# Local attention scores: two masks first, then products over four array tiles in turn

## The edit

Both banks of a tile are taken and given their masks first. Then for each pair of heads the products go to bank s0 (rows 0 to 63 of the array) and to bank s1 (rows 64 to 127), in each to both halves of the output partitions. Bank s0 is signalled full after its last product, which is now the third from the end of the 16. Number, size and values of the matmuls are the same.

```diff
+                        score_banks = []
                         for h in range(2):
                             b = take_bank(pe, f"s{h}", q, m)
                             pe.matmul(b[:, :].rearrange("p (c k) -> p c k", c=PAIRS), ident16[:, :],
                                       first_mask if t == 0 else window_mask, start=True, stop=True, skip_group_check=True)
-                            r = slice(64 * h, 64 * h + 64)
-                            for c in range(PAIRS):
+                            score_banks.append(b)
+
+                        for c in range(PAIRS):
+                            for h in range(2):
+                                r = slice(64 * h, 64 * h + 64)
                                 for win in range(2):
                                     k0 = m % K_SLOTS * P + win * WINDOW
-                                    mm = pe.matmul(b[64 * win:64 * win + 64, c * P:(c + 1) * P], q.qT[r, c, win * 64:win * 64 + 64],
+                                    mm = pe.matmul(score_banks[h][64 * win:64 * win + 64, c * P:(c + 1) * P],
+                                                   q.qT[r, c, win * 64:win * 64 + 64],
                                                    q.kT[r, c, k0:k0 + 2 * WINDOW], start=False, stop=True,
                                                    skip_group_check=True)
-                            filled(mm, f"s{h}", q, m)
+                                if c == PAIRS - 1:
+                                    filled(mm, f"s{h}", q, m)
```

## What the kernel has to compute

```python
q = l2norm(q) * qs
k = l2norm(k) * ksc
q, k = rotary_xpos(q, k)
...
# 8 heads of 64, windows of 64 tokens; a query sees its own window and the one before
sim = jnp.einsum('bhwid,bhwjd->bhwij', bq, bk)
mask = (i < j) | (i > j + WINDOW) | (j == -1)
sim = jnp.where(mask, -jnp.finfo(sim.dtype).max, sim)
attn = jax.nn.softmax(sim, axis=-1)
out = jnp.einsum('bhwij,bhwjd->bhwid', attn, bv)
```

## The kernel as it stood

| | before |
|---|---|
| median time | 1723.7 us |
| span of the profiled execution | 1722.9 us |
| PE busy | 1518.9 us, 88% |
| weight loads (PEld) | 1252.4 us, 73% |
| DVE busy | 1371.9 us, 80% |
| ACT busy | 1142.3 us, 66% |
| POOL busy | 1003.0 us, 58% |
| score products, L505, PE | 4096 records, 279.2 us busy |
| granted TensorE clock | full or near full in nearly all slices |

### Its profile

The page is one execution under the profiler, slowest core; times in us unless marked ns, Lnnn a source line. Parts: engine busy times, 40 slices in busy tenths (PEclk is TensorE's granted clock), DMA queues, the critical chain, the costliest instruction groups (busy, mean ns, idle before and its releaser), DMA issues.

```text
span 1722.9 us, 39904 instructions
## 1 busy us (share of the span) xinstructions
PE 1518.9 (88%) x14960; PEld 1252.4 (73%) x14960; DVE 1371.9 (80%) x3182; ACT 1142.3 (66%) x3677; POOL 1003.0 (58%) x513
## 2 busy tenths in 40 slices
PE   2899999987979999999748999999779899999996
PEld 1687878775767787878536878787657677878774
DVE  6988888854898989897359988888459998888953
ACT  2687777763448777777327787877543577878772
POOL 3877676731067757575138767676211787676740
PEclk9899999998989999999869999999999899999998
DMA  4111011100011101111111111111000111011101
GB/s 144 34 26 38 20 38 26 38 14 7 1 25 26 44 17 37 25 36 23 25 51 26 39 35 23 33 31 30 10 7 4 29 32 38 20 38 26 38 14 31
DMA packets 64306, 51.66 MB, mean 30 GB/s; under 512 B 39024, under 2 KB 47600, under 8 KB 64112
## 3 DMA queue, kind: packets, MB, share of 16 engines
q1 hardware_dynamic: 63248, 47.95, 12.0%
q10 hardware_dynamic: 864, 1.12, 0.2%
HBM read 7.11 MB, written 2.10 MB: 5 GB/s over the span
## 4 chain that ended last, share of the span: by engine, by line
DVE 37%; PE 25%; ACT 23%; issue 7%; DMA 2%; POOL 2%; SPq 2%; ACTq 0%; DVEq 0%; POOLq 0%
ACT probs L672 18%; DVE rope_b L804 9%; DVE rope_a L799 8%; PE bank L564 5%; DVE norm L811 4%; DVE oT L835 3%; PE bank L489 3%; PE bank L505 2%; DVE neg_max L827 2%; DVE norm L814 2%; PE bank L554 2%; PE bank L607 2%; ACT pT L679 2%; PE bank L589 2%; PE bank L514 2%
## 5 line engine op out<-in xcount | busy, mean ns | idle before, releaser
L672 ACT ACTIVATE probs<-bank,neg_max 128x128 f32<-128x128 f32 x1024 | 358.3, 401 | 138.8 <-DVE neg_max L827 138.8
L950 POOL TENSOR_TENSOR probs<-probs,inv_sum 128x1024 f32<-128x1024 f32 x128 | 251.1, 1981 | 304.3 <-DVE inv_sum L832 304.3
L946 POOL TENSOR_TENSOR inv_norm<-norm,minus_half 128x16 f32<-128x16 f32 x128 | 369.9, 2904 | 45.2 <-DVE norm L814 40.3
L941 POOL TENSOR_TENSOR rope_a<-rope_a,rope_b 128x1024 f32<-128x1024 f32 x128 | 304.8, 2381 | 88.7 <-DVE rope_b L804 81.3
L505 PE MATMUL bank<-kT,qT 64*64 64x128 f32 x4096 | 279.2, 275 | 0.0
L505 PEld LDWEIGHTS bank<-kT,qT 64*64 64x64 f32 x4096 | 217.3, 133 | 63.6 <-issue 63.6
L672 ACT ACTIVATION_READ_ACCUMULATOR probs<-bank,neg_max 128x1 f32 x1024 | 247.7, 242 | 0.0
L827 DVE TENSOR_REDUCE neg_max<-bank 128x4 f32<-128x512 f32 x256 | 166.5, 686 | 62.5 <-PE bank L505 60.6
L480 PE MATMUL bank<-wqkv_lo,hT_hi 128*128 128x512 f32 x384 | 167.9, 437 | 43.8 <-issue 24.8
L804 DVE TENSOR_TENSOR rope_b<-bank,sin_t 128x256 f32<-128x256 f32 x512 | 189.4, 409 | 0.0
L649 ACT ACTIVATE squares<-bank 128x512 f32<-128x512 f32 x256 | 152.8, 685 | 42.3 <-PE bank L482 41.3
(11 more groups left out here) (116 smaller groups left out, 3056.5 us busy)
## 6 DMA issues: line engine op xcount, KB each, us to landing
v_even<-v_odd SPq DMA_DIRECT2D x240, 128.0 KB, 2.3
shifted<-y SPq DMA_DIRECT2D x32, 128.0 KB
shifted<-y SPq DMA_DIRECT2D x32, 112.0 KB
x<-in_x SPq DMA_DIRECT2D x4, 512.0 KB, 8.5
out_x<-x SPq DMA_DIRECT2D x8, 256.0 KB, 2.3
v_odd<-in_wqkv SPq DMA_DIRECT2D x1, 768.0 KB, 4.6
v_even<-in_wqkv SPq DMA_DIRECT2D x1, 768.0 KB, 7.6
v_odd<-in_cos SPq DMA_DIRECT2D x1, 512.0 KB, 5.5
```

What stands on the lines that cost most here:

```text
L672: ins = act.activation(q.probs[:, i, :], b[:, c * P:(c + 1) * P], ACT.Exp, bias=q.neg_max[:, i:i + 1], scale=1.0, accum_out=q.row_sum[:, i ...
L941: pool.tensor_tensor(q.rope_a[:, :], q.rope_a[:, :], q.rope_b[:, :], ALU.add).then_inc(q.rope_sum_ready, 1)
L946: pool.tensor_tensor(q.inv_norm[:, :], q.norm2[:, :], minus_half[:, :], ALU.pow).then_inc(q.inv_norm_ready, 1)
L950: pool.tensor_tensor(q.probs[:, :, :], q.probs[:, :, :], inv, ALU.mult).then_inc(q.probs_ready, 1)
```

## Expected

The chain was taken to lie mostly outside the score products (2%), with ScalarE's exponentials at 18% and VectorE's rotary products at 17%. Savings of 15 us and a few us, less 4 us lost, gave 14 us saved: 1709 us, between 1688 and 1725.

## Measured

Run time went up by 0.53%.

| | before | after |
|---|---|---|
| median time | 1725.05 us | 1737.53 us |
| span of the profiled execution | 1722.9 us | 1734.4 us |
| mean granted TensorE clock | 0.960 | 0.940 |
| PE busy | 1518.9 us | 1433.7 us |
| DVE waits for the score products | 60.6 us | 24.0 us |

The kernel became slower: the ratio of the times is 1.0053, with a 95% interval of 1.0038 to 1.0068. The kernel before took from 1722.6 to 1731.5 us over 25 executions of one set, the short ones at a mean granted clock of 0.961 to 0.968 and the long ones at 0.956 to 0.961, so the experiments are compared by the ratio to the kernel before in their own set.

A forecast was written before the change was run, and what follows sets the result against it.

The forecast's parts named there:

- Four tiles at the pace of the values' matmuls: Scores stage on PE: 32 records take about 0.95 us, a stage near 1.55 us in place of 2.68.
- The saving where the chain runs through PE: Blocks whose chain runs through PE to the last bank: four maxima end some 1.5 us earlier, about ten blocks, 15 us.
- Some 4 us lost by a later first bank: Other blocks: exponentials start behind a first bank full at about 1.5 us, not 1.34; some 0.2 us in perhaps twenty.
- An earlier PE brings the projection forward by a few us: Projection behind the scores on PE: an earlier PE brings it forward too, saving a few us.
- The rival: Scores stage: four tiles not side by side, 64 ns records, first bank 1.1 us later per block, about 1745 us; slower: 0.13.

## Looking back

### Why the prediction was wrong

The forecast was 1709 us, 14 us less than before; the kernel came out at 1737.5, 0.53% slower than before and outside the range.

**The main cause.** The change took 1.1 us of PE's work out of each stage of scores. Ahead of the MLP's transpose PE then had to wait 3.6 to 4.0 us for normalised tokens where it had waited 1.3 to 1.7. In all twelve places the granted clock fell to 1.2 GHz at or behind the wait (0.54 of full speed on the mean from 1003 to 1010.5 us, for one); before, it was at 2.4 GHz in all of them. The projection stands behind the wait, and its matmuls stepped 0.43 us in place of 0.23. In all twelve places the chain of waits ran through ScalarE's exponentials and VectorE before the change, with nothing of the projection on it, and through the projection after it. A block is here the stretch from one pair of scores stages to the next; these twelve blocks became 13.5 us longer in all, and the four at the ends of the passes (the last tiles of a run through the local attention's layers) 5.1 us. The proof is by addition: ten matmuls of no use put into each of the twelve waits made the changed kernel 0.3% faster than the one before (ratio 0.9970, 0.9951 to 0.9989), and with four more waits filled, at the ends of the passes, it was 0.61% faster (0.9939, 0.9917 to 0.9962). And it is by subtraction: the kernel before, its order untouched, with half of the score products left out, became slower (1.0030, 1.0012 to 1.0048). Within one execution of the changed kernel four ends of passes had the same wait of 3.7 us: where the clock fell they grew by 1.50 to 1.73 us, and the one at full clock by 0.12. What the change costs in three long gaps, 4.8 us in its profile, is not explained.

**Four tiles at the pace of the values' matmuls: right.** A stage near 1.55 us was forecast from the 29 ns step of the matmuls with the values; it took 1.56. The terms as given, 0.95 us for 32 records and 0.55 us around them, make 1.50; measured from the first product to the next mask were 1.04 us, and 0.52 us for the two masks. The Trainium skill, page "TensorEngine Tiling (Array Packing)", section "Key Properties", says that tiles operate independently, and the trace agrees: 32 records took 1.10 us, 16 took 1.09.

**The saving where the chain runs through PE: right mechanism, a little too large.** Forecast were about ten blocks by 1.5 us, 15 us. Measured were twelve blocks by 0.85 to 1.11 us, 11.5 us. These are the blocks in which PE had no idle time ahead of the MLP's transpose. I had added up four maxima behind the faster PE and didn't ask what follows them.

**Some 4 us lost by a later first bank: wrong, harmlessly.** Forecast was that ScalarE's exponentials would start later, behind a first bank that is full later. The blocks without MLP moved by 0.03 us or less, nearly all. In one that begins at 1043.05 us before the change, the first maximum starts at 1045.67, straight behind other work of VectorE, when a bank filled in 1.34 us has long been ready. A later first bank isn't seen.

**An earlier PE brings the projection forward by a few us (3 us, to make the sum of 14): this step failed.** The projection stands in PE's order behind the MLP's transpose, and that waits for tokens whose path runs through the shift by DMA and then through VectorE: the statistics, the four maxima, the normalisation. The maxima read the score banks but did not wait for them: at 996.30 us before and at 1000.97 us after they start straight behind other work of VectorE. So PE arrived early and stood idle. The sum then counted idle PE as free. It never asked whether the full clock of these places would still be granted once PE did less. In place of the few us saved, the twelve blocks became 13.5 us longer. The page before had a hint of it: in all seven of its 40 slices with PEclk below 9 tenths, PE's own digit is 8 or less.

**The rival was the wrong one.** The slower outcome was foreseen only for tiles that don't run side by side, at 1745 us. The measured time is near that figure for an unrelated reason: the tiles ran as fast as hoped.

The Trainium skill, page "TensorE: Matmul & The Clock Gate", section "Loop structure matters more than you think", says that whether matmuls stay warm is decided by the loop nest, and its bad example has a long wait for a DMA ahead of every matmul, by which PE goes cold. Here the wait is for VectorE. The trace agrees at the longest waits, 0.54 granted from 1003 to 1010.5 us at 3.86 us of idle, with one exception: behind one wait of 3.70 us the clock stayed at 1.00.

### What to carry to other kernels

Before a matmul stage is made shorter, look for where PE will next wait for another engine, how long it waits there already, and whether what stands behind that wait is on the chain, or would be at twice its length. If the wait grows from about 1.5 to nearly 4 us, price the work behind it at half the clock: it ran so at 15 of 16 such places here. A cheap test is to put useless matmuls into the wait: if the kernel gets faster by them, the clock was the cost, and real work moved there might do the same; no run here tried that.

### What the runs showed of the hardware that was not expected

- The length of PE's wait alone did not decide whether the clock fell. With half of the products left out, it was halved at one wait of 3.09 us and stayed full at another of 3.31 us, and fell at ten of twelve. With the masks first and two tiles in turn it was halved at waits of 2.6 us and stayed full at one of 3.05 us. In the profile of the change all twelve waits of 3.6 to 4.0 us ahead of the MLP's transpose had the drop, and one of four of 3.7 us at the ends of the passes had none. The twelve of 1.2 to 1.7 us had none, in the kernel before and in the one with fills.
- The drop need not show on the instruction right behind the wait. After the 4.04 us wait that ended at 319.39 us the transposes still ran at full clock (0.66 us), and the lower level was granted from about 320 to 324 us.
- Two mask matmuls one after the other, then the products of both banks, took 2.05 us a stage with the old two tiles in turn, against 2.68 us with the masks between the products. Sixteen records step 48 ns then, not the 64 ns that one bank alone gives: the last eight products of one bank and the first of the other, on other rows, may overlap, but no run told that apart.
